# A fused state-space and mixture-of-experts layer on eight cores: every second gathered slot turned by VectorE in 32x32 squares

## Chip, cores and metric

One Trainium2 chip, all 8 cores. Each core computes one of eight sequences (2048 tokens of 1024 channels) with the same program; nothing passes between the cores. The metric is the device time in microseconds of the slowest core.

## What is computed

The reference, cut to what matters here. `_L0_attn_ref` is a state-space layer (input projection, convolution over 4 tokens, a scan, gating, output projection).

```python
def _L0_ffn_ref(x, gate_w, expert_w):
    logits = xf @ gate_w.T
    w, sel = jax.lax.top_k(logits, 2)
    w = softmax(w)
    w_full = zeros((n, 8)).at[arange(n)[:, None], sel].add(w)
    expert_out = jnp.einsum('nc,edc->ned', xf, expert_w)
    return jnp.einsum('ne,ned->nd', w_full, expert_out)

xn = _layernorm(x)
x = x + _L0_attn_ref(xn, ...) + _L0_ffn_ref(xn, gate_w, expert_w)
```

So each token goes through 2 of 8 experts, each a 1024x1024 matrix, and the two results are added with weights.

## The kernel before

The program is written by hand for each engine: a fixed order of instructions on TensorE, VectorE, ScalarE, GpSimd and SyncE, tied by semaphores. It has four stages.

1. *Start* (to about 57 us). The 16 chunks of 128 tokens are normalised on ScalarE, stored as bf16 rows in DRAM (`xnd`), and transposed by TensorE into XN.
2. *x stage* (to about 280 us). 36 units (`x_proj`, line 932) project and convolve the x, B and C channels; between them stand the 64 tiles of z (`z_proj`, line 953). VectorE does three passes of the convolution per unit (`x_conv`, line 1480, the operation at 1488). The routing is woven in: gate, two best experts, ranks, and for each of 39 slots the token numbers. A slot is 128 tokens of one expert, partly filled ones included. `slot_ids` (line 1018, after units 18, 20, 23, 25) sums one-hot products into PSUM, `ids_out` (line 1647, after unit 26 on VectorE) makes the list IDX, one column of 128 row numbers per slot.
3. *Slot stage* (about 280 to 439 us). For each slot s: GpSimd gathers 128 rows of 2 KB from `xnd` into one of three buffers XST (`slot_in`, line 750; the gather is line 761). TensorE turns it into channel-major form with eight 128x128 transposes into PSUM (`slot_transpose`, lines 1098 to 1105; the transposes are line 1103). ScalarE copies that to one of two buffers XTT (`slot_t_out`, line 1379; copy at 1385). TensorE loads the number of the slot's expert into a register (line 1119), forms addresses from it and does 8 x 2 products of 128x128 by 128x512 with that expert's weights WE, which lie in SBUF (`slot_expert`, line 1108, products at 1128). VectorE scales the result by the token's weight (`slot_out`, line 1718, operation at 1722) and SyncE stores it to DRAM (`ysd`).
4. *Scan stage* (to the end). 16 chunks: x transposes, y, state, gating, output projection; GpSimd fetches each token's two expert results (lines 842 and 850) and adds them.

Order in the slot stage on TensorE (lines 1215 to 1229): the transposes of slot s+1 come before the products of slot s. Some slots carry more work between these two: `products` with s+1 in 4, 7, 10, 13, `b_transpose` with 17, 20, `x_transpose` with 26, 27, 29, 30, 37, 38 and `y_quarter` with 33 to 36. `slot_expert(s)` waits for the read-out of slot s-2 (the PSUM half) and for the copy of slot s, and then loads the register. GpSimd issues the gather of slot s as soon as slot s-3 is transposed; after slots 2, 5, 8 and 11 it also loads a row of the last expert. PSUM for transposes is a ring of two banks, whose users are listed in order by `transpose_uses` (line 96). SyncE loads the 16 pieces of the output weights (line 606) next to the first 20 slots, and the first x channels XF (line 628) next to slots 22 and 23, for the transposes that start next to slot 25 (line 1094).

The experts' weights come from the host as WE[k], with channel 128k+p in partition p.

## Time and profile before

| | us |
|---|---|
| three runs | 620.46, 631.25, 732.44 |
| their median | 631.25 |
| the profiled execution, its own time | 624.16 |
| its span, from first to last instruction (slowest core) | 622.6 |
| spans of the eight cores | 614.6 to 622.6 |

The page and the trace are of the profiled execution on its slowest core, core 1. Busy time counts an engine's instructions; register, branch and DMA-issuing ones are left out. PE is TensorE's matmul, PEld its weight load, DVE VectorE, ACT ScalarE, POOL GpSimd, SP SyncE. Durations of matmuls are of one that passes through a pipeline, so they overlap: the distance between starts tells the rate. TensorE's granted clock on core 1 was full but for one stretch of 6.8 us at half speed in the x stage (between 150 and 200 us its mean is 0.93).

### The profile page before, as it was taken

Reading aid. Unit: us, or ns where it says so; the run is one execution under the profiler, and the core shown is the slowest. Engines: PE = TensorE matmul, PEld = TensorE weight load, DVE = VectorE, ACT = ScalarE, POOL = GpSimd, SP = SyncE. Lnnn points to the kernel's source line nnn. Section 1 sums busy time; section 2 is a strip of 40 time slices with the busy share of each in tenths; the row PEclk is TensorE's granted clock in tenths of the full one; section 3 lists DMA queues with packets and bytes.
Section 4 is the critical chain, followed back from the end, with each engine's and each line's share of the span. In section 5 each row is a group of like instructions: output and inputs, shape, how many; then the busy total and the mean of one; then the engine's idle time right before and its main releaser. Section 6 shows DMA issues by size and latency. Waiting matters only on the chain.

```text
span 622.6 us, 12454 instructions; the slowest of 8 cores (614.6 to 622.6 us)
## 1 busy us (share of the span) xinstructions
PE 595.6 (96%) x3702; PEld 305.0 (49%) x3702; DVE 411.9 (66%) x474; ACT 388.5 (62%) x504; POOL 187.9 (30%) x279
## 2 busy tenths in 40 slices
PE   1899999997999999999999999999989999999998
PEld 1755444443454544445555555555444555545544
DVE  3683687794999996742333432345788887887883
ACT  2474676837666677754444443335498888888863
POOL 3376222121121122112322222220354444244322
PEclk9999999998899999999999999999999999999999
DMA  8989999999999979848887866372599999998956
GB/s 180 289 284 165 180 198 204 206 199 201 195 193 196 187 172 182 207 120 244 232 261 238 260 189 195 122 232 71 175 295 281 327 326 317 261 284 234 260 152 204
DMA packets 72526, 135.68 MB, mean 218 GB/s; under 512 B 7248, under 2 KB 30288, under 8 KB 72464
## 3 DMA queue, kind: packets, MB, share of 16 engines
q0 software_dynamic: 23888, 54.88, 47.8%
q1 hardware_dynamic: 48576, 80.00, 38.5%
q8 instruction: 35, 0.57, 0.4%
q14 instruction: 27, 0.22, 0.1%
HBM read 112.66 MB, written 39.58 MB: 245 GB/s over the span
## 4 chain that ended last, share of the span: by engine, by line
PE 80%; DMA 8%; POOL 3%; issue 3%; DVE 2%; ACT 2%; DVEq 1%; POOLq 0%; ACTq 0%; SPq 0%
PE PA L1128 22%; PE PZ L1202 17%; PE PA L944 16%; PE PZ L967 11%; DMA sxd<-SXF 5%; DMA WZ<-wz 3%; PE PT L1103 3%; PE PT L1094 2%; PE PT L1171 2%; PE PT L1184 2%; PE PT L1173 2%; PE PA L1153 2%; DVE ACC L1488 1%; POOL RSTD L741 1%; POOL szd L772 1%
## 5 line engine op out<-in xcount | busy, mean ns | idle before, releaser
L1488 DVE SCALAR_TENSOR_TENSOR ACC<-XB,CF,ACC 128x1024 f32<-128x1024 bf16 x108 | 137.8, 1284 | 42.4 <-ACT ACC L1299 36.3
L1128 PE MATMUL PA<-WE,XTT 128*128 x624 | 141.3, 379 | 0.0
L944 PE MATMUL PA<-XN,WT 128*128 128x512 bf16 x576 | 133.1, 385 | 3.8 <-ACT ACC L1299 3.8
L1722 DVE TENSOR_SCALAR YST<-PA,WSL 128x1024 bf16<-128x1024 f32 x39 | 50.1, 1284 | 105.9 <-PE PA L1128 105.9
L1202 PE MATMUL PZ<-WOUT,GTT 128*128 128x512 bf16 (+1 forms) x512 | 118.7, 376 | 0.0
L967 PE MATMUL PZ<-WZ,XN 128*128 128x512 bf16 x480 | 111.7, 379 | 0.1
L1385 ACT COPY XTT<-PT 128x1024 bf16<-128x1024 bf16 x39 | 39.5, 1013 | 88.1 <-PE PT L1103 88.1
L944 PEld LDWEIGHTS PA<-XN,WT 128*128 128x128 bf16 x576 | 56.8, 99 | 73.6 <-issue 9.1
L1128 PEld LDWEIGHTS PA<-WE,XTT 128*128 128x128 bf16 x624 | 59.5, 98 | 64.8 <-issue 0.2
L761 POOL DMA_INDIRECT XST<-xnd,IDX x39 | 37.3, 957 | 132.9 <-PE PT L1103 95.7
L1202 PEld LDWEIGHTS PZ<-WOUT,GTT 128*128 128x128 bf16 x512 | 48.7, 98 | 53.5 <-issue 1.3
L967 PEld LDWEIGHTS PZ<-WZ,XN 128*128 128x128 bf16 x480 | 45.9, 98 | 53.9 <-issue 0.7
L728 POOL DMA_DIRECT2D WE<-we x64 | 34.4, 544 | 73.5 <-PE PA L944 35.5
L1309 ACT ACTIVATE SXF<-ACC 128x1024 bf16<-128x1024 f32 x32 | 34.0, 1064 | 31.9 <-DVE ACC L1488 18.2
L1299 ACT ACTIVATE ACC<-PA,CF 128x1024 f32<-128x1024 f32 x36 | 43.9, 1220 | 0.0
L1400 ACT CAST YG<-PT 128x512 bf16<-128x512 f32 x64 | 35.8, 593 | 13.0 <-PE PT L1173 13.0
L1755 DVE TENSOR_TENSOR YG<-YG,EC 128x1024 bf16<-128x1024 bf16 x32 | 22.0, 689 | 23.4 <-ACT YG L1400 23.4
L1407 ACT COPY GTT<-PT 128x1024 bf16<-128x1024 bf16 x32 | 30.7, 1008 | 10.8 <-PE PT L1184 10.8
L1296 ACT CAST XB<-PA 128x1024 bf16<-128x1024 f32 x36 | 36.5, 1015 | 0.0
L1392 ACT COPY SX<-PT 128x1024 bf16<-128x1024 bf16 x32 | 31.2, 1017 | 8.5 <-PE PT L1094 7.0
L1278 ACT ACTIVATE XNT<-XR,NB,RSTD 128x1024 bf16<-128x1024 f32 x16 | 19.9, 1244 | 26.2 <-POOL NB L746 26.1
L1748 DVE TENSOR_TENSOR PA<-PA,WST 128x1024 f32<-128x1024 f32 x30 | 35.5, 1225 | 0.1
(163 smaller groups left out, 702.0 us busy)
## 6 DMA issues: line engine op xcount, KB each, us to landing
WE<-we POOLq DMA_DIRECT2D x64, 256.0 KB, 19.7
ysd<-YST SPq DMA_DIRECT2D x39, 256.0 KB, 2.8
XR<-x SPq DMA_DIRECT2D x16, 512.0 KB, 22.2
sxd<-SXF SPq DMA_DIRECT2D x32, 256.0 KB, 14.3
WOS<-wo SPq DMA_DIRECT2D x16, 512.0 KB, 5.9
XF<-sxd SPq DMA_DIRECT2D x32, 256.0 KB, 7.1
SZ<-szd SPq DMA_DIRECT2D x16, 512.0 KB, 6.8
XC<-x SPq DMA_DIRECT2D x16, 512.0 KB, 10.6
```

Source lines behind the costliest of these rows:

```text
L761: e.indirect_dma_start(out=XST[s % 3][:], out_offset=None, in_=xnd, in_offset=bass.IndirectOffsetOnAxis(ap=IDX[:, s:s + 1], axis=0)).then_ ...
L944: li = e.matmul(PA[:, (n % 2) * 1024 + j * 512: (n % 2) * 1024 + (j + 1) * 512], WT[b][:, k * 128:(k + 1) * 128], XN[:, k * L + half * D + ...
L967: li = e.matmul(z_bank(u), XN[:, k * L + c * 128:k * L + (c + 1) * 128], rhs, start=(k == 0), stop=(k == NK - 1))
L1128: li = e.matmul(PA[:, (s % 2) * 1024 + j * 512: (s % 2) * 1024 + (j + 1) * 512], XTT[s % 2][:, k * 128:(k + 1) * 128], WE[k][:, bass.ds(fi ...
L1202: li = e.matmul(PZ[:, sl] if j < 2 else PA[:, 0:256], GTT[c % 2][:, k * 128:(k + 1) * 128], WOUT[:, k * D + sl.start:k * D + sl.stop], sta ...
L1296: e.copy(XB[b][:, 4:1028], ps).then_inc(xb_ev, 1)
L1299: e.activation(ACC[b][:], ps, AF.Identity, scale=CF[:, C_CW + ft * 4:C_CW + ft * 4 + 1], bias=CF[:, C_CB + ft:C_CB + ft + 1]).then_inc(acc ...
L1385: e.copy(XTT[s % 2][:], tpb(("slot", s), True)).then_inc(st_ev, 1)
L1400: e.copy(YG[c % 2][:, q * 512:(q + 1) * 512], tpb(("y", 4 * c + i))).then_inc(yb_ev, 1)
L1488: li = e.scalar_tensor_tensor(ACC[b][:], XB[b][:, 4 - t:1028 - t], CF[:, C_CW + ft * 4 + t:C_CW + ft * 4 + t + 1], ACC[b][:], ALU.mult, AL ...
L1722: e.tensor_scalar(YST[s % 2][:], PA[:, (s % 2) * 1024:(s % 2 + 1) * 1024], WSL[:, s:s + 1], None, ALU.mult).then_inc(e_ev, 1)
L1748: e.tensor_tensor(sl, sl, mid(WST[:, c * NH:(c + 1) * NH], 32, NH), ALU.mult).then_inc(s_dec, 1)
```

## The change

Slots 5, 7, ... 29 (13 of 39, `TURN`) are no longer transposed by TensorE and copied by ScalarE. Their tokens are gathered in four indirect DMAs of 128 pieces of 512 bytes (a fourth of a row). Partition 32a+i of piece g receives fourth a of the row of token 32g+i. VectorE then transposes the whole 128x1024 buffer in 32x32 squares into the layout that the products read, with a source step of 8 elements. It does so in `turn(s+2)`, right after the read-out of slot s.

For this the host gives channel 8p+k (in place of 128k+p) to partition p of WE[k]. The transposes of the other 26 slots read every eighth column accordingly. The list of the fourths' row numbers (IDQ) is made after unit 29: 16 small products spread the token numbers over the partitions (`quarter_ids`), VectorE reads them out in ten operations (`quarter_ids_out`). The first list is built in a somewhat different way, with its two parts kept. The tokens of every third slot get a third buffer, so that turning or copying slot s waits only for the products of slot s-3. The last output weight waits for the products of slot 17, as it shares memory with that buffer. Some semaphores are merged to free others.

The diff, cut to its core:

```diff
+T_FIRST = 5
+T_GROUPS = 13
+TURN = [T_FIRST + 2 * m for m in range(T_GROUPS)]
+SEL_AT = 29
...
+        if n == SEL_AT:
+            r.add(("sel", 0))
     for s in range(NSLOT):
-        r.add(("slot", s))
+        if s not in TURN:
+            r.add(("slot", s))
...
+def tensor_turned(s):
+    return sum(v not in TURN for v in range(s + 1))
+
+def gathers(s):
+    return sum(4 if v in TURN else 1 for v in range(s % 3, s + 1, 3))
...
+        XTT3 = [at("XTT%d" % (2 + i), D, BF16, off)
+                for i, off in enumerate([XNO + 15 * 2048, early[4]])]
...
+        def slot_tokens(s):
+            return XTT[s % 3] if s % 3 < 2 else XTT3[s >= 18]
...
             def slot_in(s):
...
-                if s >= 3:
-                    e.wait_ge(st_tr, s - 2)
-                e.indirect_dma_start(
-                    out=XST[s % 3][:], out_offset=None, in_=xnd,
-                    in_offset=bass.IndirectOffsetOnAxis(
-                        ap=IDX[:, s:s + 1], axis=0)
-                ).then_inc(xs_ld[s % 3], 16)
+                if s - 3 in TURN:
+                    e.wait_ge(turned, TURN.index(s - 3) + 1)
+                elif s >= 3:
+                    e.wait_ge(st_tr, tensor_turned(s - 3))
+                if s in TURN:
+                    m = (s - T_FIRST) // 2
+                    if s == T_FIRST:
+                        e.wait_ge(ids_ev, 3)
+                    for g in range(4):
+                        col = g * T_GROUPS + m
+                        e.indirect_dma_start(
+                            out=XST[s % 3][:, g * 256:(g + 1) * 256],
+                            out_offset=None,
+                            in_=xnd.rearrange("t (q c) -> (t q) c", q=4),
+                            in_offset=bass.IndirectOffsetOnAxis(
+                                ap=IDQ[:, col:col + 1], axis=0)
+                        ).then_inc(xs_ld[s % 3], 16)
+                else:
...
+            def quarter_ids():
+                e.wait_ge(id_parts, 1)
+                tp_wait(e, ("sel", 0))
+                dst = tpb(("sel", 0))
+                for a in range(4):
+                    for g in range(4):
+                        li = e.matmul(dst[32 * a:32 * a + 32,
+                                          80 * g:80 * g + 80],
+                                      ident[:, 32 * g:32 * g + 32], IDP[:],
+                                      start=True, stop=True)
+                li.then_inc(ids_mm, 1)
...
             def slot_transpose(s):
...
                     li = e.transpose(dst[:, k * 128:(k + 1) * 128],
-                                     XST[s % 3][:, k * 128:(k + 1) * 128],
+                                     XST[s % 3][:, bass.ds(k, 128, NK)],
                                      ident)
...
             def slot_expert(s):
...
-                e.wait_ge(st_ev, s + 1)
+                if s in TURN:
+                    e.wait_ge(turned, TURN.index(s) + 1)
+                else:
+                    e.wait_ge(st_ev, tensor_turned(s))
...
             for s in range(NSLOT):
                 if s + 1 < NSLOT:
-                    slot_transpose(s + 1)
+                    if s + 1 not in TURN:
+                        slot_transpose(s + 1)
...
             def slot_t_out(s):
...
-                else:
-                    e.wait_ge(e_mm, s - 1)
-                e.copy(XTT[s % 2][:], tpb(("slot", s), True)
+                elif s >= 3:
+                    e.wait_ge(e_mm, s - 2)
+                e.copy(slot_tokens(s)[:], tpb(("slot", s), True)
...
+            def turn(s):
+                e.wait_ge(xs_ld[s % 3], 16 * gathers(s))
+                e.wait_ge(e_mm, s - 2)
+                e.transpose(
+                    slot_tokens(s)[:].rearrange("p (k g i) -> p k g i",
+                                                k=NK, g=4),
+                    XST[s % 3][:].rearrange("p (g j k) -> p k g j",
+                                            g=4, k=NK)
+                ).then_inc(turned, 1)
...
                 slot_out(s)
+                if s + 2 in TURN:
+                    turn(s + 2)
...
-        we=np.ascontiguousarray(we.reshape(NE, NK, 128, D).transpose(0, 2, 1, 3)
-                                .reshape(NE, 128, NK * D)),
+        we=np.ascontiguousarray(we.reshape(NE, 128, NK * D)),
```

## Rows read from the trace of the kernel before

**Rows 1.** The page: the span, and TensorE's busy time.
```profile
span 622.6 us, 12454 instructions; the slowest of 8 cores (614.6 to 622.6 us)
...
PE 595.6 (96%) x3702; PEld 305.0 (49%) x3702; DVE 411.9 (66%) x474; ACT 388.5 (62%) x504; POOL 187.9 (30%) x279
```

**Rows 2.** Stretch 277:434: length, busy PE, PEld, DVE, ACT, POOL; clock, DMA share, GB/s.
```profile
277.00:434.00 157.00, 156.92 (x1012) 82.66 (x1010) 57.15 (x49) 66.77 (x69) 37.32 (x41) 1.00 0.67 204
```

**Rows 3.** The chain of work, 284 to 289 us: start, length, what.
```profile
284.44 0.45 PE PT L1103 x8
284.88 3.45 PE PA L1128 x16
288.34 0.45 PE PT L1103 x8
```

**Rows 4.** Groups of instructions: line, operation, shapes, count | busy, mean ns | idle before.
```profile
L1722 DVE TENSOR_SCALAR YST<-PA,WSL 128x1024 bf16<-128x1024 f32 x39 | 50.1, 1284 | 105.9 <-PE PA L1128 105.9
...
L1103 PE MATMUL PT<-CB,XST 128*128 128x128 bf16 x312 | 23.8, 219 | 0.0
```

**Rows 5.** Weight loads: the timeline of TensorE at 45 us, then two groups.
```profile
44.94 0.36 PE L926 MATMUL PA<-WDG,XN 128*128 128x40 bf16 x8
45.15 1.89 PE L967 MATMUL PZ<-WZ,XN 128*128 128x512 bf16 x8
...
L1103 PEld LDWEIGHTS PT<-CB,XST 128*128 128x128 bf16 x312 | 20.7, 98 | 9.2
...
L989 PEld LDWEIGHTS PT<-DTA,CF 128*128 128x128 f32 x2 | 0.4, 190 | 0.1
```

**Rows 6.** The x stage: timeline of VectorE, and one piece of the chain.
```profile
224.76 0.19 DVE L1650 COPY IDF<-PT 128x40 f32<-128x40 f32 x1
...
226.93 2.64 DVE L1488 SCALAR_TENSOR_TENSOR ACC<-XB,CF,ACC 128x1024 f32<-128x1024 bf16 x2
...
247.84 4.00 DVE L1488 SCALAR_TENSOR_TENSOR ACC<-XB,CF,ACC 128x1024 f32<-128x1024 bf16 x3 [1.16 <-ACT ACC L1299]
...
236.69 3.45 PE PA L944 x16
```

**Rows 7.** Groups: VectorE from SBUF to SBUF in bf16, two sizes.
```profile
L1755 DVE TENSOR_TENSOR YG<-YG,EC 128x1024 bf16<-128x1024 bf16 x32 | 22.0, 689 | 23.4 <-ACT YG L1400 23.4
...
L1762 DVE TENSOR_TENSOR YG<-YG,XD 128x2048 bf16<-128x2048 bf16 x15 | 18.4, 1226 | 1.1
```

**Rows 8.** Timeline: read-out of slot 3 (slot 4 begins at 296.64), products of slot 5.
```profile
296.54 1.28 DVE L1722 TENSOR_SCALAR YST<-PA,WSL 128x1024 bf16<-128x1024 f32 x1 [2.24 <-PE PA L1128]
...
300.54 3.62 PE L1128 MATMUL PA<-WE,XTT 128*128 x16
```

**Rows 9.** Line 1119, register loads of slots 5 and 25: ns min/median/max, start.
```profile
L1119 PEldq TENSOR_LOAD <-ESI x1: 298/298/298, 298.2 to 298.2; - x1
...
L1119 PEldq TENSOR_LOAD <-ESI x1: 301/301/301, 380.0 to 380.0; - x1
```

**Rows 10.** Timeline of TensorE's weight loads at the start of slot 25.
```profile
380.56 0.10 PEld L1128 LDWEIGHTS PA<-WE,XTT 128*128 128x128 bf16 x1
...
380.90 2.93 PEld L1128 LDWEIGHTS PA<-WE,XTT 128*128 128x128 bf16 x15 [0.25 <-issue]
```

**Rows 11.** Issues of gathers on GpSimd: slot stage (ns), and one in scan stage.
```profile
L761 POOL DMA_INDIRECT XST<-xnd,IDX x39: 944/945/1192, 251.6 to 418.9; - x39
...
445.73 1.39 POOL L842 DMA_INDIRECT U<-ysd,PU  x1 [0.27 <-issue]
```

**Rows 12.** Line 761, gathers from issue to landing: stretch 285:300, then 300:325.
```profile
DMA to landing us min/median/max: 5.6/6.1/7.3
...
DMA to landing us min/median/max: 5.6/5.8/6.6
```

**Rows 13.** XF in stretch 360:395: transposes, issues on SyncE, time to landing.
```profile
L1094 PE MATMUL PT<-CB,XF x24: 219/219/219, 380.1 to 393.3; 128*128 128x128 bf16 x24
L628 SPq DMA_DIRECT2D XF<-sxd x4: 377/467/556, 370.5 to 374.4; - x4
...
DMA to landing us min/median/max: 4.2/4.9/5.8
```

More of the change, by code:

```diff
@@ L62 @@
 C_MMID = 643
-C_END = 771
+C_QUAD = 771
+C_END = 772
 B_ID = 0
@@ L189, in build_nc @@
         wt_ld = [sem("wt_ld%d" % i) for i in range(NWT)]
-        wz_ld = [sem("wz_ld%d" % i) for i in range(2)]
         wq_ld = [sem("wq_ld%d" % i) for i in range(4)]
+        wz_ld = [wq_ld[0], sem("wz_ld1")]
         we_ld = sem("we_ld")
@@ L234, in build_nc @@
         ids_ev = sem("ids_ev")
+        id_parts = sem("id_parts")
+        turned = sem("turned")
         g_mm = sem("g_mm")
@@ L1426, in prog_scalar @@
             for s in range(NSLOT):
-                if s + 1 < NSLOT:
+                if s + 1 < NSLOT and s + 1 not in TURN:
                     slot_t_out(s + 1)
@@ L1658, in ids_out @@
                                 ).then_inc(ids_ev, 1)
[L1659 to L1662 removed]
+                parts = CMP[:, 0:80]
+                own = CMP[:, 80:120]
+                used = CMP[:, 120:160]
                 e.drain()
[L1664 removed]
+                e.tensor_scalar(used, WSL[:], 0.0, None, ALU.not_equal)
@@ L1665, in ids_out @@
+                e.tensor_scalar(own, WSL[:], 0.0, CF[:, C_IOTP:C_IOTP + 1],
+                                ALU.is_equal, ALU.mult)
                 e.drain()
-                e.tensor_tensor(own, own, pad, ALU.mult)
+                for i in range(2):
+                    e.tensor_tensor(parts[:, i * 40:i * 40 + 40],
+                                    ps[:, i * 40:i * 40 + 40], used, ALU.mult)
                 e.drain()
-                e.tensor_tensor(IDF[:], IDF[:], own, ALU.add)
+                e.tensor_tensor(parts[:, 0:40], parts[:, 0:40], own, ALU.add)
```

86 lines of the change are left out of this document (57 added, 29 removed).

## The prediction

> **What bounds the kernel now.** I read the page first, then the slot stage (the 39 slots of the expert products) in the stretches, the chain of work in order of time, and the single instructions around the start of a slot. TensorE is busy for 595.6 of the 622.6 us [rows 1]. From 277 to 434 us it is busy for 156.92 of 157.00 us, while VectorE has 57 us of work, ScalarE 67 and GpSimd 37 [rows 2]. So this stage is bound by TensorE alone, and any instruction taken off it there comes off the span, as long as nothing else takes its place. The chain shows what a slot costs it: 0.445 us for eight transposes (284.44 to 284.88), then 3.45 us for the 16 products; the next transposes begin at 288.34, one slot or 3.90 us later [rows 3]. 312 transposes stand in the trace, eight for each of 39 slots [rows 4]: one every 55.6 ns (0.445 us by eight).
>
> **What goes.** Thirteen slots (5, 7, ... 29) lose eight transposes each: 13 x 0.445 = **5.79 us** off TensorE. Their copies from PSUM on ScalarE go too; nobody waited for them, as TensorE never idled in the stage, so they count for nothing.
>
> **What comes on TensorE.** Sixteen small products (80 columns) that spread the token numbers, in the x stage after unit 29, on a busy TensorE. Eight products of 40 columns, each with its load, follow each other in 0.21 us (44.94 to 45.15), 26 ns each [rows 5]; 128 columns take 55.6. Bounds 0.42 and 0.89 us; between the two I take 36 ns each, **0.57 us**. The list of numbers of before is made in ten small operations from 224.76 to 226.93 us [rows 6], 0.22 us each; the new list has a few more, so the parts that the products read are there by about 228 us, while TensorE ends unit 29 near 233 and its two z tiles at 236.69: no wait. VectorE reads the products out in ten more, 2.2 us. It works 4.0 us on a unit there after 1.16 us of waiting [rows 6], so it is 1 us late for the next unit and level again after it; TensorE runs two units ahead of it. Nothing; if that cover failed, 2.2 us.
>
> **The 26 slots that stay with TensorE.** Their transposes now load columns that stand 16 bytes apart (bass.ds(k, 128, 8)). No strided load is in the trace. What there is: side by side, a load and its 40 columns together take 26 ns [rows 5], so the load alone streams in at most 26 ns, and a transpose lasts 55.6 ns. A load may become 2.1 times as long before it shows. Upper bound from the nearest slow load: an f32 one takes 190 ns where a bf16 one takes 98 [rows 5]; 92 ns more on 26 is 118, or 62 ns over the 55.6, x 208 = 13.0 us. Lower bound nothing (a load can't be hidden better than entirely). I take nothing, being nearest to the measured 26 ns with its room of two.
>
> The Trainium skill, "SBUF — State Buffer", section "Door 1: The DMA port swizzle", says that SBUF is read in lines of 16 bytes, that full rate needs two hits on a line, and that an access to a new line each time pays a penalty. Here each column is a new line. If the penalty were a halving, the loads would stay hidden (52 ns) and the sum be the same on TensorE; VectorE's reads, which follow the same 16-byte step, are the place where it would show, and that is the first rival.
>
> **The turn on VectorE.** One operation of 128x1024 bf16 from SBUF to SBUF. The trace has no such transpose. The read-out of a slot, of this size and the slower rate, takes 1284 ns [rows 4], one that needs half the steps 689 ns [rows 7]; the source has a step, so I take 1.28 us. Bounds 0.69 and, at half the slower rate, 2.57 us. VectorE has the time on average: two slots bring it 2 x 1.28 + 1.28 = 3.9 us in 7.35. What matters is latency, because the turn stands behind the read-out of slot v-2 and slot v waits for it. Count from the start E of slot v-1. The read-out starts some 0.35 us after its product's last issue (296.54 against 296.64 less the 0.445 of transposes) [rows 8]; here no transposes stand between, so it runs from E+0.35 to E+1.63, the turn from 1.69 to 2.97. Then TensorE's sequencer goes on: it waits, loads the expert's number into a register, and works out addresses. In slot 5 that load started at 298.17 (298.2 in the row), 0.35 us after the read-out ended at 297.82, and the products began at 300.54: 2.4 us of lead [rows 8, 9]. How little lead is enough is seen once, in slot 25: load at 380.04, first weights at 380.56, the second only at 380.90 with 0.25 us idle [rows 9, 10]. So 0.55 to 0.7 us. From turn to products that is 0.2 to 0.35 plus 0.55 to 0.7: slot v can start between E+3.72 and E+4.02. TensorE arrives at E+3.90 (3.45 of products and 0.445 of transposes of slot v+1). So the new wait all but fits: between 0 and 0.12 us each, 0 to 1.5 us in all; I take **0.5 us**. That is the tight spot of this change: every 0.1 us by which the turn is longer costs 1.3 us.
>
> **Gathers.** A turned slot has four gathers of 512-byte pieces in place of one of 2 KB rows, with the same bytes and the same 128 numbers in a list. One issue is 0.945 us [rows 11], with 0.27 between two. GpSimd then has 4 x 0.945 + 0.945 + 4 x 0.27 = 5.8 us for two slots that last 7.35: it fits. The gathers of slot v start some 0.9 us after slot v-3 is transposed, which is the start of slot v-4; the last of the four starts 3.65 us later; the turn of v comes 3.45 + 3.90 + 3.45 + 1.65 = 12.4 us after that start of slot v-4. With the landing times of this stage, up to 7.3 us early and 6.6 after 300 us [rows 12], the last piece is there at 4.55 + 6.6 = 11.2: in time, with 1.2 us to spare. For the slot behind a turned one, v+3, the gather now starts after the turn, at E+3.7, and is due at E + 3.9 + 3.45 + 3.45 = E+10.8: 7.1 us against 6.6. Nothing. These landings are from 2 KB rows; XF is loaded in 512-byte rows and its 256 KB land in 4.2 to 5.8 us [rows 13], so the small piece is not slow in itself. Below nothing is excluded, as no wait for a gather exists; above, see the second rival.
>
> **What is late next.** XF's first four loads are issued from 370.5 to 374.4 us, the slowest takes 5.8 us to land, and its transposes start at 380.1 [rows 13]: they are already just in time. Between issue and use the stage becomes shorter by one removed block of 0.445 us, so TensorE waits about **0.4 us** there (0 to 0.9). The read-outs, stores and loads of the next stage are tied to slots, not to a time, and shift with them. A copy of slots' tokens gets a third buffer, which only relaxes a wait. Shared semaphores, the host's order of the experts' rows and one late output weight move no work.
>
> **Sum.** -5.79 + 0.57 + 0.5 + 0.4 = -4.3 us. The profiled execution took 624.16 us (span 622.6 [rows 1] and 1.6 around it): **619.8 us**. The median of the three runs shown is 631.25, the lowest 620.46; the profiled one lies between them, and I give the forecast on its scale. A measurement of this kernel can tell about 2% (12.5 us) from no change, so this gain is a small one inside it.
>
> **Rivals.** (1) *The turn is slow and its wait replaces the transposes; slower than before.* An operation with twice the steps of the one of 689 ns takes 1226 [rows 7], so 1024 steps are 1.07 us. If each element read 16 bytes from the last takes two steps, the turn lasts 1.28 + 1.07 = 2.35 us, and slot v starts at E + 1.69 + 2.35 + 0.27 + 0.62 = E+4.93, 1.03 us late. Less 1.6 us in which TensorE has other work ahead of turned slots (slots 9, 19, 25, 29): 13 x 1.03 - 1.6 = 11.8. Time 624.2 - 5.8 + 0.6 + 11.8 = **630.8**. It decides from a turn of about 1.87 us on. For it: the step, and a slack near nothing. Against it: no row shows VectorE slowed by where its source lies. The rule on lines in the Trainium skill's "SBUF — State Buffer", told above, would bring this if the penalty is a halving. (2) *GpSimd becomes the bound.* In the next stage a gather with 2 KB rows took 1.39 us (445.73) while VectorE worked from SBUF to SBUF [rows 11]. If a turning VectorE does that here, two slots cost 5 x (1.39 + 0.27) = 8.3 us against 7.35, and the stage goes by 0.95 x 12 = 11.4 us less a reserve of 1: **630.2**. Against it: in the slot stage all 39 issues are at a median of 945 ns next to VectorE's read-outs. The Trainium skill, "SBUF — State Buffer", section "SBUF: two separate sides", says that an operation of VectorE that uses both ports locks GpSimd out of writing descriptors until it ends; by it this rival needs a turn in such a mode. (3) *The strided loads show.* At four times the 26 ns: 104 - 55.6 = 48 ns x 208 = 10.1 us, **629.9**. (4) *The change takes nothing off:* turn of 1.8 us, and the waits just eat the gain, near **624**; it is the lower end of (1).
>
> **Numbers.** Forecast 0.45; (1) with (4) 0.28; (2) 0.08; (3) 0.10; the rest, 0.09, is for mishaps and for runs that are better than the sum (the whole 5.8 and more). Its own range is 615 to 622; with the rivals, and with an execution that lies on the level of the lowest run (less some 4 us), 612 to 634. Faster by over 2% (under 611.7) needs more than TensorE gives up: 0.06. Slower by over 2% (over 636.6) needs two rivals together, or the upper bounds: 0.10. Within: 0.84.
>
> **What would show it.** Right: slots in the chain alternate 3.45 and 3.90 us; the transposes on XST number 208 at 55.6 ns; no idle TensorE ahead of the products of odd slots; a turn near 1.28 us; issues at 0.95 us. Wrong: turns above 1.5 us with waits of TensorE at the register load behind them; transposes of even slots further apart than 56 ns; XST landings over 7 us with idle VectorE ahead of the turns. A time over 625 us means that one of these took back the whole.

## The result, and the profile after

The changed kernel took 632.08 us (median of 6 runs, 623.31 to 654.58), the kernel before beside it 621.53 (6 runs). The ratio is 1.0089, 95% interval 1.0056 to 1.0121: slower by 0.9%, where 619.8 us and a gain of 0.7% were forecast. The two medians take in every run; the ratios in this document leave out the executions in which a whole die ran slow, which happens to every kernel at times (of the traces shown below, e7's is of such a one). The profiled execution took 623.31 us.

The page of the changed kernel, and the spans of its cores:

```profile
span 621.7 us, 12253 instructions; the slowest of 8 cores (613.7 to 621.7 us)
...
PE 587.2 (94%) x3554; PEld 302.4 (49%) x3614; DVE 437.9 (70%) x498; ACT 374.8 (60%) x491; POOL 226.4 (36%) x318
```
```profile
die 0 (median of its cores): 620.5 us, clock 0.999
die 1 (median of its cores): 614.7 us, clock 0.997
```

TensorE is busy for 8.4 us less than in [rows 1]. That figure flatters the change a little, as 60 matmul records are missing here (3554 against 3614 loads), but the work has gone where it was to go. The dies (die 0 is cores 0 to 3, die 1 cores 4 to 7) are 5.8 us apart at nearly the same clock, and the slowest core sets the time. So there are two questions: what a core of the quiet die gained, and what the other die lost.

The length of the slot stage can be read in one line per core: the first and the last start of the 624 weight loads of the expert products. Core 1 before, then cores 0 and 5 after. The line above them is that of the register operations by which TensorE's own sequencer works out addresses (ns: min/median/max):

```profile
L1128 PEldq ALU_OP  x741: 32/32/42, 280.3 to 437.8; - x186
L1128 PEld LDWEIGHTS PA<-WE,XTT x624: 95/98/98, 280.8 to 438.9; 128*128 128x128 bf16 x156
```
```profile
L1196 PEldq ALU_OP  x741: 3/32/700, 272.7 to 437.0; - x186
L1196 PEld LDWEIGHTS PA<-WE,XTT x624: 94/98/104, 273.3 to 438.2; 128*128 128x128 bf16 x156
```
```profile
L1196 PEldq ALU_OP  x741: 32/32/42, 273.7 to 430.1; - x186
L1196 PEld LDWEIGHTS PA<-WE,XTT x624: 95/98/103, 274.5 to 431.2; 128*128 128x128 bf16 x156
```

The stage took 158.1 us before (158.1 to 159.2 on all cores), takes 156.7 on core 5 (156.2 to 156.8 on cores 4 to 7) and 164.8 on core 0 (160.2 to 164.8 on cores 0 to 3, from unrounded starts). The quiet die gained about 2 us of the forecast 4.9 in this stage, the other lost 1.5 to 6.5. The register line of core 0 shows a second thing: one such operation took 700 ns there, where 42 is the longest on core 5 and in the kernel before. Such long ones are on all cores of die 0 (700 to 735 ns), and on none of die 1.

The instructions of the change, core 5: the turn, the strided transposes (loads and products), the gathers in pieces with their landing.

```profile
L1827 DVE STREAM_TRANSPOSE XTT<-XST x13: 1993/2005/2017, 291.6 to 386.3; 128x1024 bf16<-128x1024 bf16 x13
```
```profile
L1168 PEld LDWEIGHTS PT<-CB,XST x208: 142/146/157, 269.6 to 422.4; 128*128 128x128 bf16 x104
L1168 PE MATMUL PT<-CB,XST x208: 219/225/234, 269.9 to 422.4; 128*128 128x128 bf16 x104
```
```profile
L804 POOL DMA_INDIRECT XST<-xnd,IDQ x52: 940/944/983, 279.5 to 377.5; - x52
...
DMA to landing us min/median/max: 3.3/4.4/5.8
```

The turn takes 2.00 us and not 1.28. A strided weight load takes 146 ns against 98 in [rows 5]. Gathers are issued in 0.944 us, as in [rows 11], and land in 5.8 us or less. How the turn meets slot 11 on core 5 (timeline of weight loads, then of VectorE):

```profile
316.78 0.73 PEld L1168 LDWEIGHTS PT<-CB,XST 128*128 128x128 bf16 x8
317.75 0.10 PEld L1196 LDWEIGHTS PA<-WE,XTT 128*128 128x128 bf16 x1 [0.24 <-issue]
318.09 2.93 PEld L1196 LDWEIGHTS PA<-WE,XTT 128*128 128x128 bf16 x15 [0.25 <-issue]
```
```profile
313.88 1.28 DVE L1819 TENSOR_SCALAR YST<-PA,WSL 128x1024 bf16<-128x1024 f32 x1 [2.49 <-PE PA L1196]
315.08 2.00 DVE L1827 STREAM_TRANSPOSE XTT<-XST 128x1024 bf16<-128x1024 bf16 x1
```

The turn ends at 317.08, the register load starts at 317.23, the first weights come at 317.75, the second at 318.09. From the register load to the first weights it is 0.52 us, as at slot 25 before [rows 9, 10], and TensorE has two gaps of 0.24 and 0.25 us. "Issue" says that nothing in the profile held it; the timeline of VectorE shows what did.

Now a spot of core 0, the same two views. The products of slots 7 and 8 are the 32 loads from 301.00; the load at 312.24 is the first of slot 9, a turned one:

```profile
301.00 0.10 PEld L1196 LDWEIGHTS PA<-WE,XTT 128*128 128x128 bf16 x1
301.30 6.39 PEld L1196 LDWEIGHTS PA<-WE,XTT 128*128 128x128 bf16 x31 [0.21 <-issue]
...
312.24 0.10 PEld L1196 LDWEIGHTS PA<-WE,XTT 128*128 128x128 bf16 x1 [3.51 <-issue]
```
```profile
308.35 1.28 DVE L1819 TENSOR_SCALAR YST<-PA,WSL 128x1024 bf16<-128x1024 f32 x1 [6.09 <-PE PA L1196]
309.55 1.99 DVE L1827 STREAM_TRANSPOSE XTT<-XST 128x1024 bf16<-128x1024 bf16 x1
```

Slot 7's last weights were loaded from 304.2, and a read-out usually starts 0.77 us after that, here at about 305.0. VectorE had nothing else to do, and began at 308.35, 3.4 us late. The turn of slot 9 stood behind it, and TensorE's loads paused for 3.51 us. In the kernel before, TensorE's register load was 1.7 to 2.3 us ahead of the first weights of most slots (2.3 at slot 5 [rows 8, 9], 0.5 at slot 25), so VectorE's answer could be some 1 to 1.8 us late at no cost. Behind a turn that lead is 0.52 to 0.58 us.

### The profile page after: what moved, and what is told of

It reads as the page before. It is cut to its first block, busy times and chain, and to the rows that moved or that the text cites. A ratio compares the mean times of both kernels' runs of the same rounds, so it can differ in the third digit from the quotient of the medians.

```text
span 621.7 us, 12253 instructions; the slowest of 8 cores (613.7 to 621.7 us)
## 1 busy us (share of the span) xinstructions
PE 587.2 (94%) x3554; PEld 302.4 (49%) x3614; DVE 437.9 (70%) x498; ACT 374.8 (60%) x491; POOL 226.4 (36%) x318
## 4 chain that ended last, share of the span: by engine, by line
PE 83%; issue 4%; DVE 3%; POOL 3%; DMA 3%; ACT 1%; DVEq 1%; another core or an unknown queue 1%; SPq 0%; POOLq 0%; ACTq 0%
PE PA L995 20%; PE PA L1196 18%; PE PZ L1270 16%; PE PZ L1018 14%; PE PT L1159 2%; PE PT L1252 2%; PE PT L1239 2%; PE PT L1241 2%; DMA XR<-x 2%; PE PT L1168 2%; PE PA L1221 2%; DVE XTT L1827 1%; DMA XF<-sxd 1%; POOL RSTD L776 1%; POOL szd L823 1%
## 5 line engine op out<-in xcount | busy, mean ns | idle before, releaser
L1196 PE MATMUL PA<-WE,XTT 128*128 x606 | 139.2, 379 | 8.3 <-DVE XTT L1827 6.0
L995 PE MATMUL PA<-XN,WT 128*128 128x512 bf16 x562 | 128.6, 379 | 0.9 <-issue 0.2
L1270 PE MATMUL PZ<-WOUT,GTT 128*128 128x512 bf16 (+1 forms) x492 | 115.4, 376 | 1.0
L1196 PEld LDWEIGHTS PA<-WE,XTT 128*128 128x128 bf16 x624 | 60.2, 98 | 75.5 <-issue 11.8
L1456 ACT COPY XTT<-PT 128x1024 bf16<-128x1024 bf16 x26 | 26.3, 1012 | 86.4 <-PE PT L1168 70.7
L804 POOL DMA_INDIRECT XST<-xnd,IDQ x52 | 49.1, 945 | 19.8 <-issue 15.2
L812 POOL DMA_INDIRECT XST<-xnd,IDX x26 | 26.1, 1003 | 81.5 <-PE PT L1168 25.5
L920 POOL TENSOR_SCALAR RMS<-SS 128x1 f32<-128x1 f32 x16 | 4.4, 274 | 94.9 <-ACT SQJ L1489 94.9
```

Source lines behind the costliest of these rows:

```text
L804: e.indirect_dma_start(out=XST[s % 3][:, g * 256:(g + 1) * 256], out_offset=None, in_=xnd.rearrange("t (q c) -> (t q) c", q=4), in_offset= ...
L995: li = e.matmul(PA[:, (n % 2) * 1024 + j * 512: (n % 2) * 1024 + (j + 1) * 512], WT[b][:, k * 128:(k + 1) * 128], XN[:, k * L + half * D + ...
L1196: li = e.matmul(PA[:, (s % 2) * 1024 + j * 512: (s % 2) * 1024 + (j + 1) * 512], slot_tokens(s)[:, k * 128:(k + 1) * 128], WE[k][:, bass.d ...
L1270: li = e.matmul(PZ[:, sl] if j < 2 else PA[:, 0:256], GTT[c % 2][:, k * 128:(k + 1) * 128], WOUT[:, k * D + sl.start:k * D + sl.stop], sta ...
```

## The experiments

Sixteen kernels ran, in four groups, each on one chip (the second and the third on the same). Theory A: the gathers in pieces make signals late on the cores of one die. Theories S and T: of the turn's 2.0 us, its 16-byte step is what costs (S), or the turn of 2-byte elements costs it anyway (T). Theory B: it is the state of the chip. In this table the ratio is to the kernel before on the same chip. "Stage" is the first to the last weight load as above, the range over the four cores of die 0, then of die 1 (the expectations count to the first load of slot 38, 4.0 us less). "Longest" is the longest register operation of TensorE's sequencer in the stage. "Late" sums up, for a core, by how much read-outs that start 0.75 us or more after both their products and VectorE's last operation exceed the usual 0.34 us; range over the four cores.

| kernel | ratio, 95% interval | stage, us (die 0; die 1) | longest, ns | late, us |
|---|---|---|---|---|
| before | 1 | 158.1-158.7; 158.2-159.2 | 42; 42 | 0; 0-2.9 |
| changed | 1.0089 [1.0056, 1.0121] | 160.2-164.8; 156.2-156.8 | 735; 42 | 4.5-16.0; 0 |
| a0: changed, again | 1.0153 [1.007, 1.0237] | 156.3-157.6; 161.2-166.1 | 42; 737 | 0-0.6; 3.9-17.3 |
| e1: short turn | 1.0049 [1.0018, 1.008] | 155.1-158.0; 158.1-165.6 | 42; 838 | 0-1.1; 17.6-22.7 |
| e2: pieces, no turn | none given | 159.6-159.9; 162.6-167.1 | 42; 866 | 0-0.6; 4.1-14.2 |
| e3: one gather, long turn | 0.9989 [0.9977, 1.0002] | 156.7-157.6; 156.3-157.4 | 42; 42 | 0-0.5; 0-0.6 |
| e4: strided loads alone | 1.0021 [0.9999, 1.0043] | 159.6-160.4; 160.0-161.3 | 812 (once); 42 | 0-0.8; 0-0.7 |
| e5: turn first | 1.0042 [1.0016, 1.0067] | 158.1-168.4; 154.0-155.1 | 987; 42 | 9.6-26.5; 0-1.5 |
| e6: one gather, short turn | 0.9942 [0.9922, 0.9962] | 154.9-155.8; 154.6-156.7 | 42; 42 | 0-1.4; 0-1.0 |
| e7: four gathers of 32 rows | 1.02 [1.0141, 1.0259] | 165.8-187.6; 159.9-160.5 | 867; 42 | 10.5-21.9; 0 |
| e8: one gather, turn first | 0.9975 [0.9958, 0.9992] | 154.5-155.8; 154.5-157.7 | 42; 42 | 0.9-5.6; 0-3.0 |
| e9: 39 small DMAs, SyncE | 1.0046 [1.003, 1.0062] | 160.0-163.6; 160.3-161.6 | 42; 42 | 0-4.5; 0-0.6 |
| e10: 7 slots, turn first | 1.0056 [1.0043, 1.007] | 159.7-167.5; 159.0-161.5 | 802; 42 | 3.7-5.4; 1.3-4.2 |
| e11: 39 small DMAs, GpSimd | 1.0041 [1.0025, 1.0057] | 159.7-160.7; 159.6-160.5 | 42; 42 | 0-1.5; 0-2.5 |
| f0: pieces, no turn, again | 1.0086 [1.0048, 1.0124] | 159.9-161.0; 162.2-167.2 | 42; 737 | 0-1.5; 8.3-17.4 |
| f1: the pieces by plain DMAs | 0.9992 [0.9962, 1.0021] | 159.6-161.2; 159.7-161.4 | 42; 42 | 0; 0-4.4 |
| f2: two gathers a slot | 1.0024 [1.0002, 1.0045] | 159.9-161.2; 159.6-159.9 | 42; 42 | 0-2.2; 0-0.8 |
| f3: 39 tiny gathers more | 1.0138 [1.008, 1.0196] | 159.6-160.3; 163.0-169.9 | 42; 737 | 0-0.9; 14.0-21.0 |

### First group: the turn and the pieces apart

**a0**, the changed kernel again, no edit:

> The changed kernel once more, beside the others. Theory A (the gathers in pieces make signals late on one die): again cores 0 to 3 spend 156 to 161 us from the first to the last slot's start and cores 4 to 7 152 us, with VectorE's read-outs up to 2 to 4 us late behind products that have ended. Theory B (the lateness is a state of the chip or of one execution, not of the kernel): the late cores may be others, or none, and then all cores stand at 152 us and the kernel is faster than before by 1 to 2 us. Turn 2.0 us, turned slots 4.43 us behind the slot before.

The other die is the late one on this chip (spans 615.7 to 619.1 us on die 0, 621.0 to 623.9 on die 1). So the lateness comes with the kernel, and the die that has it is not always the same. It is not the accident of one execution either: die 0 is the longer one in all six executions of the first result and in all twelve of e5 below, die 1 in all four of a0, all ten of f0 and all four of f3.

**e1**, a turn that reads its squares side by side (channels of the turned slots then stand in another order):

```diff
-                    XST[s % 3][:].rearrange("p (g j k) -> p k g j",
+                    XST[s % 3][:].rearrange("p (g k j) -> p k g j",
```

> The turn reads its source side by side (32 neighbours) in place of every eighth element; the channels of turned slots are then in a wrong order, all else is as in the changed kernel. Theory S (the 16-byte step costs it one step more per element): the turn falls from 2.0 to 1.25 us, turned slots come 3.9 us behind the slot before (4.43 now), the slot stage is 5 us shorter than the changed kernel's on an undisturbed core, the kernel 613 to 616 us. Theory T (a turn of 2-byte elements takes two steps however they lie): 2.0 us, nothing moves.

The turn on core 1:

```profile
L1827 DVE STREAM_TRANSPOSE XTT<-XST x13: 1232/1234/1236, 290.6 to 384.8; 128x1024 bf16<-128x1024 bf16 x13
```

1.23 us: S holds for the turn, T falls. The 16-byte step costs 0.77 us. The 5 us that S expected of the stage did not come. On the quiet die the first 24 slots took 90.9 to 91.2 us (93.6 to 93.7 in a0), but slots 25 and 26 took 10.3 to 13.0 us (8.8 to 10.0 in a0), at the transposes of XF. The late die stays late.

**e2**, the gathers in pieces alone (no slot is turned by VectorE, so the values of 13 slots stand in other places):

```diff
-TURN = [T_FIRST + 2 * m for m in range(T_GROUPS)]
+PIECES = [T_FIRST + 2 * m for m in range(T_GROUPS)]
+TURN = []
```

> Only the gathers in four pieces: 13 slots are gathered so, but all 39 are transposed by TensorE and copied by ScalarE (the tokens of these 13 slots are then scrambled); no turn. Theory A: read-outs come late by 1 to 3 us on cores 0 to 3 as in the changed kernel, though here TensorE has 2 us of lead and shows only part of it: 1 to 4 us slower than the kernel before. Theory B: no lateness beyond that of the kernel before; the slot stage is 154.3 + 1.6 us (39 x 8 strided transposes at 61 in place of 55.6 ns), so 1.5 to 2 us slower with all cores alike.

Late read-outs on one die without a single turn: the pieces are enough. Its four times (626.9 to 666.8 us) gave no ratio; f0 repeats it.

**e3**, the turn kept, each turned slot gathered as a whole (its values are then wrong ones):

```diff
-                if s in TURN:
-                    m = (s - T_FIRST) // 2
+                if False:
...
-    return sum(4 if v in TURN else 1 for v in range(s % 3, s + 1, 3))
+    return sum(1 for v in range(s % 3, s + 1, 3))
```

> The turn with a single gather of 2 KB rows for every slot (the tokens of turned slots are scrambled); all else is as in the changed kernel. Theory A: the lateness goes, cores 0 to 3 need 152 us for the slot stage like 4 to 7, the kernel is 4 us faster than the changed one and 2 us faster than the one before. Theory B: as the changed kernel, late signals on the same die. If the turn is 2.0 us here too, the layout of the gather has nothing to do with its length.

No late read-out over 1.0 us on any core, longest register operation 42 ns, and the stage at 156.3 to 157.6 us everywhere, near the quiet die of the changed kernel. This is the chip on which a0 and e1 had a late die, so B falls: the state of a chip alone does not do it. The ratio is that of no change, where theory A expected a gain of 2 us. One line for core 5:

```profile
L1196 PEldq ALU_OP  x741: 32/32/42, 278.2 to 433.9; - x186
```

### Second group: what is left of each cost

**e4**, the kernel before with strided loads on all 39 slots:

```diff
-                                     XST[s % 3][:, k * 128:(k + 1) * 128],
+                                     XST[s % 3][:, bass.ds(k, 128, NK)],
```

> The kernel before with one edit: TensorE's transposes of all 39 slots read every eighth element (and the expert weights' rows are laid out to fit). One gather per slot, nothing turned by VectorE. In the changed kernel's trace eight strided transposes take 0.04 us longer than eight plain ones. Theory S (the stride costs a little, and TensorE is the bound): the pitch of a slot grows from 3.90 to 3.94 us, the stretch from the products of slot 0 to those of slot 38 by 1.5 us, and the whole by 1 to 2.5 us (ratio 1.002 to 1.004). Theory of the prediction (strided loads cost nothing): ratio within 0.001 of 1. Both: no read-out starts late, since no gather is in pieces. If late read-outs show here too, the stride and not the pieces would be their cause, and the ratio would be 1.005 to 1.01.

The transposes on core 1:

```profile
L1103 PEld LDWEIGHTS PT<-CB,XST x312: 140/146/155, 270.1 to 426.5; 128*128 128x128 bf16 x156
L1103 PE MATMUL PT<-CB,XST x312: 219/225/232, 270.3 to 426.6; 128*128 128x128 bf16 x156
```

The pitch of a plain slot is 3.94 us in place of 3.90, and the stage is longer by 1.9 us (mean of the cores, 160.4 against 158.5). The whole is +0.2%, at the edge of what is measured.

**e5**, the changed kernel with the turn ahead of the read-out of slot s:

```diff
-                slot_out(s)
                 if s + 2 in TURN:
                     turn(s + 2)
+                slot_out(s)
```

> The changed kernel with one edit: the turn of slot s+2 stands ahead of the read-out of slot s on VectorE and not behind it. What it computes is unchanged. The turn can then run while the products of slot s run, so the products of slot s+2 wait for the read-out alone. Theory W (the 0.53 us that TensorE stands before each turned slot is the wait for the turn, and this stand also takes TensorE's lead away, by which late signals come to cost time): a turned slot follows 3.95 us behind the slot before it and not 4.43, the stretch from slot 0 to slot 38 falls by up to 6.9 us on cores without late signals (from 152.5 to 146 to 148), late signals cost less than in the changed kernel, and the whole comes to 612 to 619 us (ratio 0.985 to 0.995). Theory P (the four pieces land too late: the last issue of a turned slot ends some 4 us before this turn would start, and a landing takes up to 5.8 us; the turn then holds the read-out behind it): most of the gain is lost again, the read-out of even or odd slots starts 0.5 to 1.5 us late at its wait for the turn, and the ratio is 0.995 to 1.01. Theory A (late signals on one die set the slowest core whatever the order on VectorE): two or more cores of one die keep 5 to 15 us of late read-outs, ratio 1.00 to 1.01.

Both W and A: the quiet die has the shortest stage of a kernel that keeps the reference's output, 154.0 to 155.1 us, 4 us less than before, and spans of 611.1 to 614.3 us. The other die has up to 26.5 us of late read-outs and spans up to 626.0. P showed in part: turns waited up to 2.1 us for a landing, but the stage was short all the same. The ratio, 1.0042, is outside W's range and inside A's.

**e6**, e1 and e3 together, both costs gone:

> The changed kernel with both suspected costs taken away at once: one gather of whole rows for each turned slot, and a turn that reads its squares side by side (turned slots then hold other tokens' or channels' values, in the wrong places; all the work of TensorE and VectorE stays). In the two runs with one of them gone the turn took 1.235 us (side by side) and the late read-outs were gone (one gather). If the two add: no stand of TensorE before a turned slot, no late read-outs, the strided loads stay; the stretch from slot 0 to slot 38 takes 149 to 150 us on every core against 154.6 in the kernel before, the whole 616.5 to 618.5 us (ratio 0.990 to 0.994), which is what the prediction's sum would have given with its own terms. Rival (something else takes the time, as VectorE's queue or a later stage that waits for a transfer): the stretch is as short as that and the whole is not, or the stretch stays at 152 to 153; ratio 0.997 to 1.00.

```profile
L1196 PEldq ALU_OP  x741: 32/32/42, 273.7 to 428.0; - x186
L1196 PEld LDWEIGHTS PA<-WE,XTT x624: 95/98/108, 274.3 to 429.1; 128*128 128x128 bf16 x156
```

Core 5: 154.8 us. The eight cores average 155.4 against 158.5 before, 3.1 us less, and the ratio 0.9942 is 3.6 us of 622.8. The forecast sum gave 4.3. This is what the change is worth if turn and gathers cost what the prediction put them at.

**e7**, the pieces' count of gathers with whole rows (32 each, always the first 32 tokens), no turn:

```diff
-                            out=XST[s % 3][:, g * 256:(g + 1) * 256],
-                            in_=xnd.rearrange("t (q c) -> (t q) c", q=4),
-                                ap=IDQ[:, col:col + 1], axis=0)
+                            out=XST[s % 3][32 * g:32 * g + 32, :],
+                            in_=xnd,
+                                ap=IDX[0:32, s:s + 1], axis=0)
```

> As the run with pieces alone (13 slots gathered by four DMAs, all 39 slots transposed by TensorE with strided reads), but each of the four DMAs moves 32 whole rows of 2 KB in place of 128 pieces of 512 bytes: as many DMAs and semaphore signals on GpSimd's queue, a fourth of the packets (the four take the tokens of the first 32 rows, so those slots hold other tokens). Theory A1 (the number of small packets makes the signals late): read-outs are late for under 1 us a core in sum, ratio 1.002 to 1.004, which is the stride's own. Theory A2 (the number of DMAs and of their signals does it): read-outs come late on one die by 5 to 20 us in sum, ratio 1.005 to 1.015, as with the pieces.

A2 holds, A1 falls: a fourth of the packets, and the largest ratio of all, above A2's own range. The stages of cores 2 and 3 (180.6 and 187.6 us) are upper figures; cores 0 and 1 (169.0 us at most, with late read-outs of 13.4 and 10.5 us in sum) show the effect without them.

### Third group: order, dose and other DMAs

**e8**, e3 with the turn first:

> The changed kernel with two edits: one gather of whole rows for each turned slot (turned slots then hold wrong values, all the work stays), and the turn ahead of the read-out of the slot two before. The turn itself keeps its 16-byte step and takes 2.0 us. Theory W (the turn's length costs only through its place): it costs as little as the short turn, so no stand before a turned slot, the stretch from slot 0 to slot 38 150 to 151 us on all eight cores, read-outs late by under 2 us in sum, ratio 0.990 to 0.995, as in the run with both costs gone. Rival (a long turn costs wherever it stands, by holding the read-outs behind it): stretch 152 to 153, ratio 0.997 to 1.00.

W holds for the stage (154.5 to 155.8 us on six cores, with a turn of 2.0 us): a long turn costs by its place and hardly by its length. The ratio 0.9975 lies in the rival's range and not in W's. Two cores (157.4 and 157.7 us) waited at the first XF transposes; their slots 25 and 26 took 12.6 and 12.9 us where 8.9 to 9.9 were usual before. The kernel before took 622.8 us in e6's group and 619.5 in this one, on one chip, so ratios of different groups can't be compared to a few tenths of a per cent.

**e10**, every fourth slot turned, turn first:

```diff
-T_GROUPS = 13
-TURN = [T_FIRST + 2 * m for m in range(T_GROUPS)]
+T_GROUPS = 7
+TURN = [T_FIRST + 4 * m for m in range(T_GROUPS)]
```

> The changed kernel with the turn first, and every fourth slot from 5 to 29 turned in place of every second: 7 slots, 28 pieces' gathers in place of 52. The output is the reference's. A turned slot saved 0.34 us in the stretch on cores without late signals (4.4 us for 13), so 7 save some 2.4 us less what the strided reads of the other 32 slots cost (1.2 us more than in the kernel before). Theory D (late signals grow with the number of DMAs): read-outs are late by half of what they are in the run with 13, 5 to 15 us in sum on one die; the lead hides most of it, and the ratio is 0.998 to 1.003. Theory K (they come with a certain density of DMAs, not by their count): with 7 in two slots' place they vanish or stay as bad; where they vanish the ratio is 0.995 to 0.998.

Nearer to D, and outside both ranges. Register operations over 200 ns are fewer (five on three cores; 43 on four cores in e5), so there is a dose. The late read-outs tell less: sums up to 5.6 us occur without any added gather (e8). On cores without such operations the first 24 slots gained 1.4 to 2.0 us, and slot 25 gave it back: it took 7.2 to 8.0 us there, against 4.4 to 5.5 before, with TensorE waiting 1.9 us on core 7 and 2.6 on core 4 for XF.

**e9** and **e11**, e4 with three small DMAs more for each of the 13 slots, by SyncE and by GpSimd:

```diff
+                for g in range(3):
+                    e.dma_start(out=IDQ[:, 13 * g:13 * g + 13].bitcast(F32),
+                                in_=d["cf"][:, 13 * g:13 * g + 13]
+                                ).then_inc(turned, 16)
```

> The kernel before with strided loads (ratio 1.002 by itself) and three small DMAs (128 rows of 52 bytes each, with a semaphore of their own) more for each of the 13 slots, issued on SyncE's queue. So as many DMAs as with the pieces, but not by GpSimd and with hardly any bytes. Theory N (every DMA's completion adds signals, and their number makes others late): read-outs late by 5 to 20 us in sum on one die, ratio 1.005 to 1.02. Theory G (it is GpSimd's way of issuing, with descriptors that it writes itself): no late read-outs beyond 2 us a core, ratio 1.001 to 1.004.

> As the run with three small DMAs on SyncE's queue, but the same 39 DMAs are issued by GpSimd, each group behind the gather of its slot. Theory G (GpSimd's way of issuing makes signals late) expects late read-outs here and not there: 5 to 20 us in sum on one die, ratio 1.005 to 1.02. Theory N (number of DMAs, whoever issues) expects the same in both. If neither has late read-outs, the cause needs gathers by a list or larger rows, and stays open.

Both slow the kernel by 0.4%, of which strided loads are some 0.2 (e4, in another group). Neither brings a long register operation, on the chip on which e5 and e7 had them up to 987 ns. Read-outs were late by 4.5 us in sum on one core of e9, more than the 2.9 of the kernel before and than the 2 that theory G allowed and less than the 5 to 20 of theory N. So neither the number of DMAs and their signals, nor GpSimd as the issuer, is the cause. G expected 1.005 and more for e11 and falls too.

### Fourth group: what in the gathers does it

All without turns, with strided loads, on one chip. **f0** is e2 again.

> The run with pieces alone again (13 slots gathered by four gathers of 512-byte pieces, all slots transposed by TensorE with strided reads), as the control of the three runs beside it on the same chip. If late read-outs belong to the pieces on every chip: ratio 1.005 to 1.025, read-outs late by 5 us and more in sum on some cores. If it was the earlier chip's: ratio 1.001 to 1.004.

```profile
die 0 (median of its cores): 617.5 us, clock 1.000
die 1 (median of its cores): 624.3 us, clock 0.999
```

**f1**, the four pieces by plain DMAs from fixed places:

```diff
-                        e.indirect_dma_start(
...
-                                ap=IDQ[:, col:col + 1], axis=0)
+                        e.dma_start(
+                            out=XST[s % 3][:, g * 256:(g + 1) * 256],
+                            in_=xnd[m * 128:(m + 1) * 128,
+                                    g * 256:(g + 1) * 256]
```

> As the control, but the four DMAs of each of the 13 slots are plain ones (128 rows of 512 bytes from fixed places, as many bytes and packets, issued by GpSimd in the same places; those slots hold other tokens). Theory I (a gather by a list, and not a DMA as such, makes TensorE's signals late): no late read-outs over 2 us a core, ratio 1.001 to 1.004 while the control is at 1.005 or more. Theory M (four DMAs of GpSimd's that carry the slot's bytes do it, list or not): as the control.

```profile
die 0 (median of its cores): 617.9 us, clock 1.000
die 1 (median of its cores): 618.4 us, clock 1.000
```

**f2**, two gathers of 1 KB rows for each of the 13 slots (their values are then wrong ones):

> As the control, but each of the 13 slots is gathered by two gathers of 128 rows of 1 KB (26 gathers more become 13 more; those slots hold other tokens). Theory of a dose (lateness grows with the number of gathers): a third of the control's late read-outs or less, ratio 1.002 to 1.006. Theory of a threshold (only four back to back do it): none, ratio 1.001 to 1.004.

**f3**, as e11, but the three are gathers by a list of 64-byte rows that nobody uses:

```diff
-                    e.dma_start(
-                        out=IDQ[:, 13 * g:13 * g + 13].bitcast(F32),
+                    e.indirect_dma_start(
+                        out=IDQ[:, 16 * g:16 * g + 16].bitcast(BF16),
+                        in_=xnd.rearrange("t (q c) -> (t q) c", q=32),
+                        in_offset=bass.IndirectOffsetOnAxis(
+                            ap=IDX[:, s:s + 1], axis=0)
```

> As the run with three small plain DMAs more by GpSimd, but the three are gathers by a list (128 rows of 64 bytes), behind the slot's one whole gather. As many gathers as the control, with hardly more bytes. Theory I (each gather by a list makes signals late): as the control, ratio 1.005 or more. Theory J (it takes gathers that carry the slot's data, or that the slot waits for): no late read-outs over 2 us a core, ratio 1.001 to 1.005.

One line for the register operations of f3 on core 7 and on core 3, then of f1 on core 7:

```profile
L1205 PEldq ALU_OP  x741: 2/32/737, 272.2 to 441.7; - x186
```
```profile
L1205 PEldq ALU_OP  x741: 32/32/42, 271.7 to 431.0; - x186
```
```profile
L1194 PEldq ALU_OP  x741: 32/32/42, 272.6 to 431.7; - x186
```

Theory I holds, with two misses (cores 4 and 5 of f1 had 2.1 and 4.4 us of late read-outs, over the 2 that it allowed, and f1's ratio is below its range): plain DMAs with the same bytes, packets and places of issue cost nothing to be measured and bring no long register operation, 39 tiny gathers by a list bring as much as the real pieces. Thirteen more gathers (f2) bring none, 39 more (e2, f0, f3, e7) bring many. Core 7 of f3, weight loads within one slot's products:

```profile
364.36 1.02 PEld L1205 LDWEIGHTS PA<-WE,XTT 128*128 128x128 bf16 x6
366.10 0.34 PEld L1205 LDWEIGHTS PA<-WE,XTT 128*128 128x128 bf16 x3 [0.72 <-issue]
366.87 0.10 PEld L1205 LDWEIGHTS PA<-WE,XTT 128*128 128x128 bf16 x1 [0.42 <-issue]
368.31 0.21 PEld L1205 LDWEIGHTS PA<-WE,XTT 128*128 128x128 bf16 x2 [1.35 <-issue]
```

All waits of a slot stand ahead of its products, so no semaphore of the kernel stops TensorE here. What stands between the products are the sequencer's own register operations, and the gaps between loads reach 1.35 us. Late signals and long register operations are then likely two faces of one thing, sequencers that are held up for moments; that link is argued, not shown. The long operations do not keep to the moments at which the core's own GpSimd issues a gather: of 156 over 200 ns on the late dies of the changed kernel, a0, e5, f0 and f3, 78 overlap such an issue or its edges, which is no more than chance would give, as the issues, each with 0.3 us behind it, fill 57% of the stage.

## Why the prediction was wrong, point by point

**The bound** held. TensorE was the bound, and the eight transposes of 13 slots came off it: a pair of slots takes 7.40 us in e6 (3.30 and 4.10) against 7.80.

**"Gathers. ... Nothing"** is the step that turned the sign. Its arithmetic on time held: issues of 0.944 us, landings of at most 5.8 us on core 5. What failed was the assumption behind it, that GpSimd's issues touch others only through its own time and the landings. With the 39 added gathers by a list, the cores of one die have late read-outs and long register operations, and in the changed kernel their stage takes 1.5 to 6.5 us more than before. Taking them out of the changed kernel moves it from 1.0153 (a0) to 0.9989 (e3) on one chip; putting them alone beside strided loads gives 1.0086 (f0), where plain DMAs give 0.9992 (f1). Rival (2) named GpSimd, but by another mechanism: issues of 1.39 us under a turning VectorE. They stayed at 0.944, so it did not occur.

**"The turn on VectorE ... I take 1.28 us"** was mis-sized: 2.00 us, inside the bounds 0.69 to 2.57. The step has a price of 0.77 us (e1 against a0), where the prediction took it as the slower rate and no more. The Trainium skill, "SBUF — State Buffer", section "Door 1: The DMA port swizzle", has full rate depend on two hits on a line of 16 bytes. The traces agree in direction, with 2.00 against 1.23 us when each element lies in a new line; the factor is 1.6, where rival (1) reckoned with a step more for each element. That rival gave 2.35 us for the turn and 11.8 us for the wait.

**"Every 0.1 us by which the turn is longer costs 1.3 us"** was too steep. 0.77 us cost 2.8 us over the ten turned slots up to slot 23: from the first load of slot 0 to that of slot 24 the quiet cores need 93.7 us in the changed kernel and 90.9 in e6. That is 0.28 each where the rule gives up to 0.77. The wait ahead of a turned slot was there (slot 11: 4.43 us behind slot 10 against 4.10 in e6), but a slot that has other work ahead hid it (slots 17 and 19 no longer than in e6), and the slack at 1.28 us was larger than the 0 taken: e6, with a turn of 1.23 us, has none of these waits, so the 0.5 us of the sum was nothing.

**"I take nothing" for strided loads** was mis-sized: 0.04 us a slot (3.94 against 3.90), 1.0 us for 26 slots, of the bounds 0 to 13.0. A load went from 98 to 146 ns by the profile's count, and all but 5 to 6 ns of it stay hidden.

**"What is late next"**: right in kind, too small. XF's transposes at slot 25 were to cost 0.4 us; slot 25 took 5.8 to 7.0 us in e6 (mean 6.4) against 4.4 to 5.5 before (mean 4.8). The pattern of pairs (4.10 in place of 3.90) explains 0.2 of that; the other 1.4 go with the wait for XF (1.2 us in the mean of e6's cores, 0.1 before). The prediction shortened the way from issue to use by one block of 0.445 us and kept the landing. In e6 the last of the four loads is issued 1.2 us before the first weights of slot 24, where it was mostly 1.7 before, and lands in 5.9 to 7.0 us (5.1 to 5.7 before), on the four cores each for which the traces tell it.

**The small terms** held: the 16 spreading products take 0.36 us (forecast 0.57). With the terms as measured the stage's sum is -5.8 + 1.0 + 1.4 = -3.4 us, against -3.1 in e6. With the turn's wait it would be -3.4 + 2.8 = -0.6 us. But the two do not add: where the turn delays the stage, XF is waited for less (slot 25 takes 5.4 us in the mean of e3, 6.4 in e6), and e3 shows -1.4 in the stage and -0.1% (0.7 us) in the whole. That is near rival (4), nothing gained, and it is what the change would have been worth without the late signals.

**What stays open.** Why gathers by a list do this, whether it is the list or the longer time for which GpSimd is busy with such an issue (0.95 us, where a plain one in f1 or e11 takes 0.55 to 0.60), why only on one die (die 0 in the first result and on the chip of the second and third groups, die 1 on the two others), and whether there is a threshold between 13 and 39 more of them in this stage (21 more in e10 gave a little). What e5 would bring without the lateness is seen only through e8 (0.9975). No version that keeps the reference's output beat the kernel before.

## What to carry to other kernels

Count the gathers by a list, not only their bytes and their issue time: four gathers in place of one for 13 slots cost 0.7% (f0, less the 0.2% of strided loads) to 1.6% (a0 against e3) here, though GpSimd had the time. When an engine runs ahead of its waits, that lead can pay for late signals; a change that puts an operation between a read-out and the next products spends it, so measure the lead (register load to first weights) before and after. Put the added operation ahead of the one that the bound engine waits for where its data allow: a turn of 2.0 us then cost the stage no more than one of 1.2, on six of eight cores.

## What the runs showed of the hardware that was not expected

- With 39 gathers by a list added among 13 slots, register operations of TensorE's sequencer took up to 987 ns (median 32, longest 42 in most runs without them) and VectorE's read-outs began up to 5 us late, on the four cores of one die only. With 39 plain DMAs added it did not happen. One such operation (812 ns) also occurred with strided loads alone (e4, core 2).
- A transpose on VectorE of 128x1024 bf16 in 32x32 squares takes 1.23 us with its source side by side and 2.00 us with 16 bytes between elements.
- A weight load of 128 columns with 16 bytes between elements takes 146 ns in place of 98, and lengthens a run of transposes only from 55.6 to 61 ns each.
- 39 small DMAs more, of 52-byte rows, came to 1.0046 and 1.0041 with strided loads, by SyncE and by GpSimd, where strided loads alone had 1.0021 in another group of runs: no difference between the issuers, and at most a small cost.
